# A deformable-convolution block: the offset convolution with stationary weights, and the order of a two-way branch

## The edit

The offset convolution holds `w_off` as the stationary operand and streams half an image from the padded copy `gn_pad`, which VectorE now writes itself; the shifted copies made by ScalarE and the copy made by GpSimd go. The offsets come out with channels on the partitions, so ScalarE adds the bias, TensorE turns them back by a matmul with the identity, and ScalarE copies them again. Absolute values of the distances move from VectorE to ScalarE. VectorE's calls are reordered, and its second half of `sources` comes behind the products. The flag is reversed: the near way stands in the first (If) body, and everything up to the end of the kernel is emitted in both bodies (`rest`, abridged).

```diff
+FIRST = ("near_base", "identity")
...
-                pool.memset(gn[g][:, :, 0:H + 2:H + 1, :], 0.0).then_inc(s["edge_set"], 1)
-                pool.memset(gn[g][:, 0, 1:H + 1, 0:1], 0.0).then_inc(s["edge_set"], 1)
-                pool.memset(gn[g][:, 2, 1:H + 1, W - 1:W], 0.0).then_inc(s["edge_set"], 1)
...
-                pool.tensor_copy(gn_pad[g][:, 2:H + 2, 2:W + 2], gn[g][:, 1, 1:H + 1, :]).then_inc(s["pad_done"], 1)
...
+                dve.wait_ge(s["pad_set"], g + 1)
+                dve.tensor_scalar(gn_pad[g][:, 2:H + 2, 2:W + 2], x_in[g][:].rearrange("p (h w) -> p h w", h=H),
+                                  gn_mv[:, g, 0:1], r[:, g, 4:5], ALU.subtract, ALU.mult).then_inc(s["pad_done"], 1)
...
+            def cap(q):
+                dve.wait_ge(s["abs_done"], q + 1)
                 flat = hat[q][:].rearrange("p k n -> p (k n)")
-                dve.wait_ge(s["dist"], 2 * q + 2)
-                link(dve.scalar_tensor_tensor(out=flat, in0=flat, scalar=-1.0, in1=flat, op0=ALU.mult, op1=ALU.max))
                 dve.tensor_scalar(flat, flat, 1.0, 1.0, ALU.min, ALU.subtract).then_inc(s["hat_done"], 1)
...
+            def rest(mode):
+                convolve(mode)
+                chain_step(0, 0)
+                chain_gram(0, 0)
...
             for g in range(G):
                 group_norm(g)
-            for g in range(G):
-                sources(g)
-            for q in range(PARTS):
-                if q == PARTS - 1:
+            sources(0)
+            distances(0)
+            cap(0)
+            for q in range(PARTS - 1):
+                products(q, (0, 1))
+                distances(q + 1)
+                if q == PARTS - 2:
                     largest()
-                hats(q)
-                if q == PARTS - 1:
-                    decide()
-                products(q)
+                products(q, (2, 3))
+                cap(q + 1)
+            decide()
+            products(PARTS - 1, range(GB))
+            sources(1)
             dve.wait_ge(s["near_done"], 1)
-            far_flag = dve.value_load(is_far[0:1, 0:1], min_val=0, max_val=1)
+            near = dve.value_load(is_near[0:1, 0:1], min_val=0, max_val=1)
             links = count[0]
-            with dve.If(far_flag):
-                convolve("far")
+            with dve.If(near):
+                rest("near")
             count[0] = links
             with dve.Else():
-                convolve("near")
...
+                rest("far")
...
-            def sides(g):
-                act.wait_ge(s["gn_mid"], g + 1)
-                act.wait_ge(s["edge_set"], 3 * g + 3)
-                mid = gn[g][:, 1, 1:H + 1, :]
-                act.copy(gn[g][:, 0, 1:H + 1, 1:W], mid[:, :, 0:W - 1]).then_inc(s["gn_side"], 1)
-                act.copy(gn[g][:, 2, 1:H + 1, 0:W - 1], mid[:, :, 1:W]).then_inc(s["gn_side"], 1)
             def offsets(q):
                 act.wait_ge(s["off_mm"], q + 1)
-                act.copy(off[:, q].rearrange("p k a -> p (k a)"), off_ps[q % 2][:, 0:GB * OC]).then_inc(s["off_done"], 1)
+                if q == 0:
+                    act.wait_ge(s["woff_in"], 32)
+                if q >= 2:
+                    act.wait_ge(s["back_mm"], q - 1)
+                act.activation(off_c[:, q % 2, :], off_ps[q % 2][0:GB * OC, 0:P], ACT.Identity,
+                               bias=b_off[0:GB * OC, 0:1]).then_inc(s["bias_done"], 1)
+            def turned(q):
+                act.wait_ge(s["back_mm"], q + 1)
+                act.copy(off[:, q].rearrange("p k a -> p (k a)"), back_ps[q % 2][:, 0:GB * OC]).then_inc(s["off_done"], 1)
+            def magnitude(q):
+                act.wait_ge(s["dist"], 2 * q + 2)
+                flat = hat[q][:].rearrange("p k n -> p (k n)")
+                act.activation(flat, flat, ACT.Abs).then_inc(s["abs_done"], 1)
...
-                sides(g)
             offsets(0)
+            turned(0)
+            magnitude(0)
             offsets(1)
+            turned(1)
+            magnitude(1)
+            offsets(2)
+            turned(2)
             weights(0)
-            offsets(2)
             offsets(3)
+            magnitude(2)
+            turned(3)
             weights(1)
+            magnitude(3)
             act.wait_ge(s["near_done"], 1)
-            far_flag = act.value_load(is_far[0:1, 0:1], min_val=0, max_val=1)
-            with act.If(far_flag):
-                convolve("far")
+            near = act.value_load(is_near[0:1, 0:1], min_val=0, max_val=1)
+            with act.If(near):
+                rest("near")
             with act.Else():
-                convolve("near")
...
+                rest("far")
...
-            def offsets(q):
+            def offsets(q, taps):
                 g, h = divmod(q, HALVES)
-                out = off_ps[q % 2][:, 0:GB * OC]
+                if q == 0:
+                    pe.wait_ge(s["woff_in"], 32)
+                if q >= 2:
+                    pe.wait_ge(s["bias_done"], q - 1)
+                pe.wait_ge(s["pad_done"], g + 1)
+                for k in taps:
+                    ky, kx = divmod(k, KS)
+                    r = h * (H // 2) + ky + 1
+                    mm = pe.matmul(off_ps[q % 2][0:GB * OC, 0:P], w_off[:, k, :], gn_pad[g][:, r:r + H // 2, kx + 1:kx + 1 + W],
+                                   start=(k == 0), stop=(k == TAPS - 1), skip_group_check=True)
+                if k == TAPS - 1:
+                    mm.then_inc(s["off_mm"], 1)
+            def back(q):
                 if q == 0:
                     pe.wait_ge(s["tab0_in"], 16)
-                    pe.wait_ge(s["woff_in"], 32)
                 if q >= 2:
                     pe.wait_ge(s["off_done"], q - 1)
-                pe.matmul(out, at["ones"][0:1, :], b_off[:], start=True, stop=False, skip_group_check=True)
-                pe.wait_ge(s["gn_mid"], g + 1)
-                pe.wait_ge(s["edge_set"], 3 * g + 3)
-                for kx in (1, 0, 2):
-                    if kx != 1:
-                        pe.wait_ge(s["gn_side"], 2 * g + (1 if kx == 0 else 2))
-                    rows = gn[g][:, kx].rearrange("p r c -> p (r c)")
-                    for ky in range(KS):
-                        o = (h * (H // 2) + ky) * W
-                        mm = pe.matmul(out, rows[:, o:o + P], w_off[:, ky * KS + kx, :], start=False,
-                                       stop=(kx == 2 and ky == KS - 1), skip_group_check=True)
-                mm.then_inc(s["off_mm"], 1)
+                pe.wait_ge(s["bias_done"], q + 1)
+                pe.matmul(back_ps[q % 2][:, 0:GB * OC], off_c[:, q % 2, :], ident[0:GB * OC, 0:GB * OC], start=True, stop=True,
+                          skip_group_check=True).then_inc(s["back_mm"], 1)
             def count_near():
+                pe.wait_ge(s["tab1_in"], 16)
                 pe.wait_ge(s["near_max"], 1)
...
             keep_busy(5)
-            offsets(0)
-            offsets(1)
-            offsets(2)
+            offsets(0, range(TAPS))
+            offsets(1, range(KS))
+            back(0)
+            offsets(1, range(KS, TAPS))
+            offsets(2, range(KS))
+            back(1)
+            offsets(2, range(KS, TAPS))
+            offsets(3, range(KS))
+            back(2)
             transposes(0)
-            offsets(3)
+            offsets(3, range(KS, TAPS))
+            keep_busy(1)
+            back(3)
+            transposes(1)
             count_near()
-            transposes(1)
             pe.wait_ge(s["near_done"], 1)
-            far_flag = pe.value_load(is_far[0:1, 0:1], min_val=0, max_val=1)
-            with pe.If(far_flag):
-                convolve("far")
+            near = pe.value_load(is_near[0:1, 0:1], min_val=0, max_val=1)
+            with pe.If(near):
+                rest("near")
             with pe.Else():
-                convolve("near")
...
+                rest("far")
```

More of the change, by code:

```diff
@@ L53, in constants @@
     t["far_x"] = (col[:, None] + (k % KS - 1)[None])[..., None] - np.arange(W)
-    t["ones"] = np.ones((P, P))
+    t["ones"] = np.ones((P, 1))
     t["step_identity"] = (ch[:, None] == np.arange(C)[None]) * float(T * HEADS)
@@ L66, in constants @@
     return {n: np.ascontiguousarray(a.reshape(P, -1).astype(np.float32)) for n, a in t.items()}
-FIRST = ("near_base", "ones")
+FIRST = ("near_base", "identity")
 def build(nc, ap):
@@ L93, in build @@
         w_off = sb("w_off", [P, TAPS, GB * OC])
-        b_off = sb("b_off", [1, GB * OC])
+        b_off = sb("b_off", [P, 1])
         w_k = sb("w_k", [P, TAPS, P])
@@ L109, in build @@
         gn_r = sb("gn_r", [P, G, 6])
-        gn = [sb(f"gn{g}", [P, KS, H + 2, W]) for g in range(G)]
+        off_c = sb("off_c", [GB * OC, 2, P])
         gn_pad = [sb(f"gn_pad{g}", [P, H + 4, W + 4]) for g in range(G)]
@@ L114, in build @@
         near_max = sb("near_max", [P, 2])
-        is_far = ctx.enter_context(nc.sbuf_tensor("is_far", [1, 1], mybir.dt.int32))
```

(224 more changed lines are left out.)

## The computation

```python
xn = group_norm(x)                      # per image and channel
off = conv3x3(xn, w_off) + b_off        # 18 channels: (dy, dx) of 9 taps
for tap k, pixel (i, j):
    y, x_ = i + ky - 1 + dy, j + kx - 1 + dx
    sampled[k] = bilinear(xn, y, x_)    # zero outside the image
x = x + einsum(w_dcn, sampled)
t = tokens(x); t = t + attention(layernorm(t)); t = t + experts(layernorm(t))
```

## Baseline

| | |
|---|---|
| median of three runs | 95.09 us |
| profiled execution: time | 94.78 us |
| profiled execution: span of the trace | 92.9 us |
| busy: PE / DVE / ACT | 72.8 / 35.4 / 28.6 us |
| weights copies L562 on ACT | 12, 5.4 us busy, 11.6 us idle before them |
| output DMA, issue to landing | 1.7 us |

### Its profile

One profiled execution on the slowest core, in us unless ns is written; L12 is line 12 of the kernel. 1 busy time (PEld: TensorE's weight loads), 2 busy tenths in 40 slices (PEclk: granted clock), 3 DMA queues, 4 the chain that ended last, 5 costly groups with the idle time before them and its releaser, 6 DMA issues. The chain is left out here.

```text
span 92.9 us, 3547 instructions
## 1 busy us (share of the span) xinstructions
PE 72.8 (78%) x1622; PEld 59.8 (64%) x1622; DVE 35.4 (38%) x109; ACT 28.6 (31%) x74; POOL 3.3 (4%) x23
## 2 busy tenths in 40 slices
PE   5999999063099999999779969879557696399980
PEld 4789999061089897888568847557334473296860
DVE  0279999997000052052710233020100315584130
ACT  4243023014045910014310153343142150845300
POOL 7014000000000000000000000000000000000000
PEclk9999999955558999999999999999999999999999
DMA  2999300000000000000000000000000000000003
GB/s 50 319 372 324 145 7 0 0 0 11 4 14 7 0 7 0 7 0 7 0 7 0 0 0 7 7 0 7 0 7 7 0 7 0 0 4 0 7 0 113
DMA packets 2102, 3.36 MB, mean 36 GB/s; under 512 B 402, under 2 KB 1442, under 8 KB 2082
## 3 DMA queue, kind: packets, MB, share of 16 engines
q1 hardware_dynamic: 1794, 2.61, 8.5%
q10 hardware_dynamic: 288, 0.46, 1.4%
HBM read 2.81 MB, written 0.26 MB: 33 GB/s over the span
## 5 line engine op out<-in xcount | busy, mean ns | idle before, releaser
L770 PE MATMUL banks<-wts,src 32*32 32x108 f32 x432 | 12.2, 263 | 0.1
L770 PEld LDWEIGHTS banks<-wts,src 32*32 32x32 f32 x432 | 11.0, 107 | 1.3 <-issue 0.5
L746 PE MATMUL banks<-table,prod 128*128 128x128 f32 x36 | 6.7, 351 | 4.0 <-issue 4.0
L331 DVE COPY samp<-banks 128x324 f32<-128x324 f32 x9 | 4.4, 492 | 11.9 <-PE banks L770 11.6
L562 ACT COPY wts<-banks 128x384 f32<-128x384 f32 x12 | 5.4, 484 | 11.6 <-PE banks L746 11.5
L727 PE MATMUL banks<-w_off,gn 128*128 128x72 f32 x72 | 8.9, 278 | 0.0
L727 PEld LDWEIGHTS banks<-w_off,gn 128*128 128x128 f32 x72 | 8.3, 192 | 0.3
L746 PEld LDWEIGHTS banks<-table,prod 128*128 128x128 f32 x36 | 5.6, 184 | 4.6 <-issue 4.5
L788 PE MATMUL banks<-samp,w_k 128*128 128x256 f32 x36 | 8.3, 383 | 0.1
L788 PEld LDWEIGHTS banks<-samp,w_k 128*128 128x128 f32 x36 | 6.6, 189 | 1.3 <-issue 0.3
L899 PE MATMUL banks<-q_t,gram 32*32 32x64 f32 x256 | 5.7, 217 | 2.0 <-issue 1.0
(11 more groups left out here) (110 smaller groups left out, 89.4 us busy)
## 6 DMA issues: line engine op xcount, KB each, us to landing
w_k<-in_w_k SPq DMA_DIRECT2D x1, 576.0 KB, 6.1
table<-in_table SPq DMA_DIRECT2D x1, 564.0 KB, 4.9
w<-in_w SPq DMA_DIRECT2D x2, 256.0 KB, 4.0
w_off<-in_w_off ACTq DMA_DIRECT2D x1, 324.0 KB
x_in<-in_x SPq DMA_DIRECT2D x2, 128.0 KB, 3.1
q_t<-in_q_t SPq DMA_DIRECT2D x1, 128.0 KB, 4.9
v_t<-in_v_t SPq DMA_DIRECT2D x1, 128.0 KB, 5.8
gate_w<-in_gate_w SPq DMA_DIRECT2D x1, 128.0 KB, 4.4
```

Of the source, the lines that this page charges most:

```text
L331: dve.tensor_copy(samp[g][:, :, 2 * br * BASE:2 * (br + 1) * BASE], smp_ps[n % 3][:, 0:BAND].rearrange("p (k n) -> p k n", k=TAPS)).then_i ...
L746: mm = pe.transpose(ring[f % RING][:, kx * P:(kx + 1) * P], prod[q][:, ky * KS + kx].rearrange("p b n -> p (b n)"), ident)
L770: mm = pe.matmul(out[rows, :, :, 6 * bc:6 * bc + 6], src[g][rows, br * ACROSS + bc, :], around(g, br, bc)[rows], start=True, stop=True, ti ...
```

## Measured

The edit saved 4.6% of the run time.

The kernel after is faster: over twelve runs of each, the ratio to the kernel before is 0.9542 with a 95% interval of 0.9482 to 0.9603, which is 4.4 us of 95.1. The medians of all runs are 92.08 us (90.17 to 100.07) after and 96.33 us (94.73 to 103.02) before; both kernels have executions that are several microseconds slower, and the ratio leaves them out. The profiled execution of the kernel after took 92.14 us at a span of 90.3 us, a second one 90.63 us at 88.8 us.

The account below looks back on a forecast made before the run. Bound around the branch by a chain to the flag and what follows it. Flag 20.0 plus 2.0 us starts the transposes at 22.0 instead of 25.7, gaining 3.7, nothing charged at the end: 91.4 us, range 89.0 to 94.4.

Parts of the forecast that it names:

- the register load: Ahead of part 2's transposes, rival: the load waited behind earlier transposes and copies; earlier flag and new order removed the hole.
- a taken branch as such: At the flag's branch, rival: any taken branch costs several microseconds however near its target; the hole of about 4 us stays.
- The hole: TensorE idle before part 2's transposes, 3.99 us: mostly instruction fetch after the jump; half, 2.0 us, stays.
- The flag: Branch flag written at about 20.0 us instead of 21.06, as VectorE loses absolute values and half its source transposes moves behind.
- The sum around the branch: Part 2's transposes start at 20.0 + 2.0 = 22.0 us instead of 25.7, a gain of 3.7 us.
- The clock: Around the branch: granted clock sags about as long as before, since TensorE still pauses ahead of the branch.
- The end: Kernel end: new jump over the second body, partly hidden by the 1.7 us output transfer; nothing charged in the likeliest case.
- the strongest way to the other side: Register load and branch alone make the hole; end jumps outlast the transfer by 1.5 us or more; then about 95.8 us.
- The total: Whole kernel: 91.4 us, range 89.0 to 94.4; chance 0.76 of being faster by over 2%.

## Review

### Why the prediction was right

**The main cause** of the gain is that TensorE no longer jumps over the long far body while nothing is left for it to do. From the written flag to the first transposes it took 4.65 us before and 1.16 us after. With the branch alone changed it took 1.15 us, with everything but the branch changed 5.02 us, and with the old branch but the far loop left out of its body 1.52 us. TensorE's branch instruction itself took 3.58 us before, 0.08 us after and 0.46 us with the far loop left out. So it is the length of code jumped over, and neither the register load nor a taken branch as such. While the long branch ran, the DMA queues moved nothing but instruction packets, three in the kernel before; where the branch was short they moved none before the transposes. The Trainium skill, "Runtime: NRT & Kernel Launch", section "Instruction fetch mechanics", says that a taken branch whose target is outside the pages at hand forces a fetch before execution goes on. These runs agree, with 3.5 us as its price on TensorE here (4.65 - 1.15).

**The hole.** The prediction read most of the 4 us hole as the fetch after the jump and let half of it, 2.0 us, stay for register load and branch. The mechanism was right, but the half had no row behind it: it was taken of the 3.99 us that TensorE stood idle and then added to the flag, from which the step was 4.65 us. What stayed was 1.16 us after the flag, 0.92 us of it up to the branch, so 0.8 us were given away in this term.

**The flag.** It was put at 20.0 us, by taking absolute values and source transposes off VectorE, and came at 20.41. The term was mis-sized, because VectorE waits for most of what it was spared. It was spared 2.4 us of absolute values and 1.1 us of source transposes. Against that the offsets of part 0 arrive 1.07 us later (9.16 against 8.09 us), for which it waits 1.16 us, and it waits 0.63 and 1.39 us for ScalarE's absolute values in parts 0 and 2. Taken alone, all of this was worth almost nothing: with the branch as before, the transposes started 0.15 us earlier than in the kernel before (25.56 against 25.71), and the first contraction even 0.57 us later (36.32 against 35.75), while the granted clock stayed at 0.5 until 30.0 us instead of 28.6. Only with the cheap branch does the earlier flag pay: 21.57 us for the whole change against 22.47 for the branch alone.

**The sum around the branch.** Start at 22.0 us and a gain of 3.7 us were predicted; 21.57 and 4.14 us were measured. The two errors, in the hole and in the flag, partly cancelled.

**The clock.** It was said to sag about as long as before. It did not: the clock was at 0.5 from 18.4 to 28.6 us before and from 21.3 to 24.7 us after. That changed little in the sum, because the sag behind the start of the transposes was about as long (2.9 us before, 3.1 after); the nine transposes took 2.15 us in both kernels, and from their start to the first contraction it took 10.04 us before and 10.12 after.

**The end.** Nothing was charged for the new jump over the second body, with 1.5 us or more as the strongest way to the other side. This step failed: the tail behind the last output's issue is 2.9 us instead of 1.8, and with the second body left out it is 1.8 again. The jump costs 1.2 us at the end. TensorE's jump, 3.4 us from 85.6 us on, is over when the output lands at 89.1 us; ScalarE issues the last output first and jumps then, and comes through only at 90.0 us. The 95.8 us named for the other side do not follow from its terms: with the flag 1.06 us earlier and 1.5 us at the end it would be 95.5.

**The total.** 91.4 us were predicted. The ratio of 0.9542 on 95.1 us gives 90.7. By the traces: 4.1 us won at the branch, 1.2 us lost at the end, and between them the attention layers up to the search for the largest logits, from 0.3 us longer to 1.3 us shorter than before in the two traces (33.82 and 32.21 us against 33.55). The branch and the end thus give 2.9 us of the 4.4, and that the total came within 1 us of the forecast is in part luck. On one of the chips used the lowest times of the two kernels were 92.64 and 90.63 us, only 2.0 us apart; why is open.

The wandering stage has two parts. TensorE's pauses that are put down to "issue" add up to 3.7 us there in the kernel before and to 2.7 and 1.8 us in the two traces after; its busy time was 25.69 us at full clock before, and 26.89 and 26.20 us at a mean clock of 0.95 after. In these three traces every such pause of 0.4 us or more ends 1.3 to 1.5 us after a 16 KB instruction packet has landed (in the hole it was 1.5 us), so they look like instruction fetches too, without any jump. What places the pauses and the sags was not tested.

### What to carry to other kernels

A data-dependent branch should let the likely way fall straight through, and the unlikely long body should stand behind it; the price of a long jump is paid in full where the engine has waited for the flag and has nothing queued. Look for it in the trace as idle time put down to "issue" that begins where all inputs are long there, as a long branch record on that source line, and as instruction packets in the DMA queues meanwhile. Emitting the rest in both bodies only moves the jump to the end, where it cost 1.2 us here, because the engine that issues the last output jumps only afterwards. With the near way first and the rest emitted once, behind the bodies, the jump fell behind 4.15 us of queued matmuls, TensorE showed no hole and the end was as short as before; that this kernel is faster is not shown by its times.

### What was not expected of the hardware

The jump hides behind queued work: TensorE crossed the far body with no gap (4.06 us from contraction to the next transposes, against 3.99 without a jump), although the jump itself took 3.97 us, where the same kind of jump with an empty queue cost 3.5 us. Its price also varies: from flag to start it was 4.65 us in the kernel before and 5.02 us with the old branch and the early flag. The 0.37 us between them lie in the branch itself (3.58 against 3.96 us); why is open. And the end jump shows in different waits: with the branch alone changed the SyncE queue waited 3.0 us for the output and 0.2 us more, in the kernel after 2.1 and 1.0 us. The tail was about 3.0 us either way, and ScalarE came to its closing instruction 2.7 us after its branch in both.
